# A two-layer decoder block on eight cores: order of the first loads and norms, and a new division of labour in the quantised linear stage

## The chip, the cores and the metric

One Trainium2 chip, all eight cores. Each core takes one of four batch rows and computes all 512 tokens of it up to the first quantised linear layer; from there on it keeps its own half (256 tokens), so that two cores share a batch row. There is no traffic between cores. The metric is device time of the slowest core, in microseconds; lower is better. Engines are named as in the profile: PE (matmul), PEld (weight load), DVE (vector), ACT (scalar/activation), POOL (gpsimd), SP (the queue that issues the loads).

## The reference

For x of shape (4, 512, 512), in float32:

```
x = x + attn_ffn(layernorm(x))            # 2 layers: retention attention with decay and group norm, then gelu FFN 512-2048-512
x = x + expert(layernorm(x))              # two SmoothQuant int8 linears, weights = fside (512x512) and ctx (512x256)
x = x + mlp(layernorm(x))                 # router top-2 weight, a routed and a shared silu MLP

def smooth_quant_linear(x, w):            # x [T, D], w [O, D]
    s   = sqrt(max(colmax|x|, EPS) / max(colmax|w|, EPS)); s = max(s, EPS)
    xs, ws = x / s, w * s
    x_scale = max(rowmax|xs|, EPS) / 127;  w_scale = max(rowmax|ws|, EPS) / 127
    x_q = clip(round(xs / x_scale), -127, 127);  w_q = clip(round(ws / w_scale), -127, 127)
    return x_q @ w_q.T * x_scale * w_scale.T
expert: h = smooth_quant_linear(x, fside); a = silu(h[:, :256]) * h[:, 256:]; return smooth_quant_linear(a, ctx)
```

## The kernel before

Almost all of the time is PE work on float32 split in a high and a low part (`split_product`, lines 205 to 212, three matmuls for one product). Every engine runs its own hand-written list of work; the lists meet only in named semaphores, of which each `wait_ge` names one. A layer has an attention stage and an FFN stage of eight items each; an item is one 128-column chunk of heads (or 512 of the FFN) for one half of the tokens. `ITEMS` fixes the order: chunk 0 half 0, chunk 1 half 0, chunk 0 half 1, and so on. So the first two items (n = 0 and 1) need only tokens 0 to 255 of x, and the third needs the second half.

**The start.** SP issues the loads in this order: x rows 0 to 127, x rows 128 to 255, the key and value part of the first weight chunk (`raw_kv`), its query and gate part (`raw_in0`), decays, the second weight chunk (`load_in(1)`, semaphore `raw_in1`, 1 MB), five small ones (stacked identity, two pieces of the causal mask, router, own half), then the second half of x (`x_loaded2`, 512 KB), two output-weight chunks and the bias rows. All of them go to one hardware queue. DVE computes mean and variance of the first half (`input_stats`, `input_var`), POOL raises to the power -1/2 (`input_pow`), DVE writes the normalised rows (`input_rows`), PE turns them. The input norm and the first layer's norm are folded in one (`in_both`); `input_resid` then scales x itself with the first norm alone, so that it can serve as the residual. For the second half, DVE runs `input_resid` of the first half and `input_stats` in item 0 ahead of masking the scores, `input_var` behind it, `input_rows` in item 1 (line 1331, behind the state sum) and `input_resid` in item 2. PE turns the second half in item 1 (`ln_turn`, line 343), behind `values(0)` and the key turn.

**The quantised stage, first linear.** The normalised x stands in `q_x` (rows) and turned in PSUM banks 0, 1, 4, 5. DVE finds the column maxima and the smoothing factors S_ and its reciprocal RS. Then, before the change:
- ACT scales two of the four turned tiles of x by RS, DVE the other two (line 1524); PE turns them back to rows (line 670) in banks 3, 6, 7, 0.
- PE spreads S_ over a row in bank 2 (line 665). DVE multiplies |W| by that row and takes row maxima in one instruction (line 1528, four of them); POOL multiplies the turned W by S_ (line 1837); PE turns W back.
- DVE: W's row scales, then four row maxima of x from PSUM (line 1533), then x's row scales.
- ACT rounds W (adding 1.5 * 2^23, line 1063, four) and then x (line 1067, three), DVE rounds the fourth x tile (line 1536). The magic number is subtracted by POOL (three W tiles, line 1841, two x tiles, line 1844) and DVE (lines 1539, 1541, 1546); the result is bf16.
- PE turns the integers (lines 692, 707), DVE clips them (lines 1544 and 1553, two each) and PE runs the 16 matmuls (line 717). DVE scales the result (line 1561), ACT takes silu (line 1073), DVE multiplies (line 1565), and the second linear begins.
- ACT also picks this core's half of the residual (line 1059, `x2_second`) and POOL adds it (line 1848); that is needed only at the end of the second linear. `keep_running` matmuls (line 634) compute nothing.

## Time and profile before

| | us |
|---|---|
| median of 3 runs | 516.25 |
| lowest, highest | 513.65, 566.95 |
| the profiled execution, whole | 513.76 |
| its span on the slowest core (3) | 512.0 |
| spans of the eight cores | 510.6 to 512.0 |
| PE busy, share of the span | 494.6, 97% |
| quantised stage, last FFN product to first MLP product | 385.5 to 429.6 |

The span runs from a core's first to its last instruction; 1.76 us of the profiled execution lie around it. In the timelines quoted below each row is start, duration, engine, source line, operation, output <- inputs, shape and count, and in brackets the idle time ahead of it with what ended it. A row with a count covers several instructions in a row.

### The profile page before, as it was taken

What the parts mean: (1) busy time and instruction counts of PE and PEld (TensorE: products, weight loads), DVE (VectorE), ACT (ScalarE), POOL (GpSimd) and SP (SyncE); (2) the same over time, 40 slices, a digit from 0 to 9 for tenths busy, and PEclk for the clock granted to TensorE, in tenths of its full rate; (3) what the DMA queues carried; (4) which work ended last, traced back from release to release, by engine and by line L of the source; (5) the groups of instructions that cost most, each with busy time, mean ns of one, the idle gap of its engine ahead of it and who ended that gap; (6) DMA issues with size and microseconds to landing.
All of it is one profiled execution on the core that took longest, in us unless ns stands there. A gap on an engine that the chain in (4) does not pass through costs nothing.

```text
span 512.0 us, 8799 instructions; the slowest of 8 cores (510.6 to 512.0 us)
## 1 busy us (share of the span) xinstructions
PE 494.6 (97%) x3506; PEld 436.0 (85%) x3506; DVE 356.1 (70%) x580; ACT 209.6 (41%) x396; POOL 238.7 (47%) x176
## 2 busy tenths in 40 slices
PE   6989999999999999999999999999998989999997
PEld 2889999998999998999999888999985446999996
DVE  5886767678575183866676776397497984788883
ACT  3465545573243223555554643244331631343320
POOL 1145732772563254337527734632554602664751
PEclk9999999999999999999999999999999999999999
DMA  7603204414224001042025483212023000153521
GB/s 218 222 2 124 83 1 127 149 56 164 84 83 120 4 15 68 1 109 99 2 68 179 141 271 125 82 64 103 0 84 123 1 2 0 55 194 123 205 84 41
DMA packets 10616, 47.07 MB, mean 92 GB/s; under 512 B 1744, under 2 KB 2128, under 8 KB 6352
## 3 DMA queue, kind: packets, MB, share of 16 engines
q1 hardware_dynamic: 10288, 46.42, 27.6%
q8 instruction: 28, 0.46, 0.4%
q10 hardware_dynamic: 288, 0.09, 0.1%
q14 instruction: 12, 0.10, 0.1%
HBM read 45.99 MB, written 0.52 MB: 91 GB/s over the span
## 4 chain that ended last, share of the span: by engine, by line
PE 78%; DVE 8%; issue 6%; POOL 4%; DMA 2%; ACT 1%; SPq 0%; POOLq 0%; DVEq 0%
PE bank L210 22%; PE bank L212 21%; PE bank L211 21%; PE bank L420 2%; PE bank L463 2%; DMA raw_in<-wa_attn_dram 2%; PE bank L447 1%; PE bank L343 1%; POOL ffn_hidden L1718 1%; PE bank L407 1%; PE bank L391 1%; PE bank L450 1%; PE bank L472 1%; POOL y_rstd L1722 1%; POOL rstd L1727 1%
## 5 line engine op out<-in xcount | busy, mean ns | idle before, releaser
L210 PE MATMUL bank<-x_turned,w_in 128*128 128x256 f32 x528 | 152.4, 289 | 0.9 <-issue 0.4
L212 PE MATMUL bank<-x_turned,w_in 128*128 128x256 f32 x528 | 149.3, 283 | 0.0
L211 PE MATMUL bank<-x_turned,w_in 128*128 128x256 f32 x528 | 149.3, 283 | 0.0
L210 PEld LDWEIGHTS bank<-x_turned,w_in 128*128 128x128 f32 x528 | 100.9, 191 | 5.9 <-DVE w_in L1140 1.8
L1718 POOL TENSOR_TENSOR ffn_hidden<-hidden,one 128x512 fp32r<-128x512 f32 x41 | 51.5, 1259 | 107.3 <-ACT hidden L1025 69.4
L211 PEld LDWEIGHTS bank<-x_turned,w_in 128*128 128x128 f32 x528 | 101.1, 191 | 0.4
L212 PEld LDWEIGHTS bank<-x_turned,w_in 128*128 128x128 f32 x528 | 101.0, 191 | 0.0
L1140 DVE TENSOR_TENSOR ffn_hidden<-hidden,ffn_hidden 128x512 fp32r<-128x512 f32 x41 | 56.9, 1394 | 48.7 <-POOL ffn_hidden L1718 48.7
L210 PE MATMUL bank<-w_out,ffn_hidden 128*128 128x512 f32 x164 | 64.8, 395 | 0.0
L211 PE MATMUL bank<-w_out,ffn_hidden 128*128 128x512 f32 x164 | 64.1, 391 | 0.0
L212 PE MATMUL bank<-w_out,ffn_hidden 128*128 128x512 f32 x164 | 63.9, 390 | 0.0
L1750 POOL TENSOR_TENSOR w_in<-raw_in,w_in 128x1024 fp32r<-128x1024 f32 x23 | 59.8, 2601 | 1.5
L1025 ACT ACTIVATE hidden<-bank,params 128x256 f32<-128x256 f32 x64 | 30.2, 474 | 68.4 <-PE bank L212 68.2
L1140 DVE TENSOR_TENSOR w_in<-raw_in,w_in 128x1024 fp32r<-128x1024 f32 x25 | 47.0, 1883 | 2.5 <-ACT w_in L871 1.2
L1718 POOL TENSOR_TENSOR w_in<-raw_in,one 128x1024 fp32r<-128x1024 f32 x23 | 44.4, 1929 | 7.0 <-PE bank L212 4.8
L887 ACT ACTIVATE w_out<-raw_out 128x1024 fp32r<-128x1024 f32 (+2 forms) x25 | 29.9, 1195 | 23.7 <-PE bank L212 23.7
L210 PE MATMUL bank<-w_in,x_turned 128*128 128x256 f32 x128 | 37.1, 290 | 0.9 <-DVE x_turned L1140 0.8
L1140 DVE TENSOR_TENSOR w_out<-raw_out,w_out 128x1024 fp32r<-128x1024 f32 (+2 forms) x27 | 36.4, 1355 | 2.1 <-ACT w_out L887 1.8
L212 PEld LDWEIGHTS bank<-w_out,ffn_hidden 128*128 128x128 f32 x164 | 30.8, 188 | 6.7
L212 PE MATMUL bank<-w_in,x_turned 128*128 128x256 f32 x128 | 36.2, 283 | 0.0
L211 PE MATMUL bank<-w_in,x_turned 128*128 128x256 f32 x128 | 36.2, 283 | 0.0
L210 PEld LDWEIGHTS bank<-w_out,ffn_hidden 128*128 128x128 f32 x164 | 30.9, 188 | 6.0 <-issue 0.4
(235 smaller groups left out, 905.6 us busy)
## 6 DMA issues: line engine op xcount, KB each, us to landing
raw_in<-wa_mlp_dram SPq DMA_DIRECT2D x9, 1024.0 KB, 7.4
raw_in<-wa_ffn_dram SPq DMA_DIRECT2D x8, 1024.0 KB, 9.6
raw_out<-wb_ffn_dram SPq DMA_DIRECT2D x8, 1024.0 KB, 7.3
raw_in<-wa_attn_dram SPq DMA_DIRECT2D x7, 1024.0 KB, 6.8
raw_out<-wb_mlp_dram SPq DMA_DIRECT2D x9, 512.0 KB, 5.2
raw_out<-wb_attn_dram SPq DMA_DIRECT2D x8, 256.0 KB, 4.2
raw_in<-wa_attn_dram SPq DMA_DIRECT2D x2, 512.0 KB, 8.7
quant_area_attn<-quant_w_dram SPq DMA_DIRECT2D x1, 1024.0 KB, 6.7
```

The costliest lines, as they stand in the source:

```text
L210: pe.matmul(out_, wh, vh, start=start, stop=False)
L211: pe.matmul(out_, wh, vl, start=False, stop=False)
L212: return pe.matmul(out_, wl, vh, start=False, stop=stop)
L343: mm = pe.transpose(bank[banks[k // 2]][:, at_ + t * P:at_ + (t + 1) * P], xn[:, t, k * P:(k + 1) * P], ident[:, :])
L391: mm = pe.transpose(bank[0][:, t * P:(t + 1) * P], krow[:, n % 2, t, :], ident[:, :])
L420: mm = pe.matmul(bank[2 + r][:, j * HALF:HALF + j * P], kT[rows, n % 2, kp, keys], qT[rows, n % 2, qp, rest], start=(kp, qp) == (0, 0), st ...
L463: mm = pe.matmul(y_bank(n)[:, at_:at_ + HEAD], yT[:, r, t * P:(t + 1) * P], centre[:, :], start=True, stop=True)
L887: act.activation(WB[:, g % 2, 0, 0:n], rawB[:, g % 2, 0:n], ACT.Copy).then_inc(s["wb_hi"], 1)
L1025: act.activation(hid[:, ft, :], bank[ft][:, 0:HALF], ACT.Gelu_apprx_tanh, bias=b1[:, l * CHUNKS + c, ft:ft + 1]).then_inc(s["f_gelu"], 1)
L1140: return dve.tensor_tensor(dst, full, f(hi), ALU.subtract)
L1718: return pool.tensor_tensor(hi, full, one[:, 0:1].to_broadcast([P, n]), ALU.mult)
L1750: pool.tensor_tensor(WA[:, g % 2, 1, 0:WSPLIT], rawA[:, g % 2, 0:WSPLIT], f(WA[:, g % 2, 0, 0:WSPLIT]), ALU.subtract).then_inc(s["wa_lo_fi ...
```

## The change

1. SP: a wait on `raw_in0` ahead of the five small loads and the second half of x; a wait on `raw_in1` ahead of the output weights, bias rows and all later loads.
2. Start, DVE: in item 0 the order becomes `input_stats`, `input_var`, masks, `input_rows` (all for the second half); `input_resid` of the first half moves to item 1, behind `k_low`. Small buffers get a column for each of the four tiles. `input_pow` on POOL stays in its place.
3. Quantised stage: PE first spreads RS over bank 3, then S_ over bank 2, both behind `qs_rs`. ACT writes |x| over `x0` ahead of that. DVE takes x's row maxima from |x| times the RS row, in the same fused instruction as W's, ahead of W's. ACT scales all four turned tiles of x. PE turns back x tiles 1 to 3, then W, then x tile 0 (whose bank holds the RS row until DVE is done).
4. ACT rounds all four x tiles, then W tiles 0 and 1; DVE rounds W tiles 3 and 2. Integers: POOL x 1, 2, 3 and W 0; ACT x 0 and W 1 (line of its own, bias -1.5 * 2^23); DVE W 3 and 2. `x2_second` on ACT moves behind `qr_copied`.
5. PE turns the x integers first (banks 6, 7), then W's; the fillers are counted anew; DVE clips x, then W. The matmuls of the first two row tiles run k = 0, 1 first and k = 2, 3 once the second W clip is there.

The core of the diff:

```diff
@@ sync
             load_in(1)
+            sp.wait_ge(s["raw_in0"], 16)
             for dst, src in ((ident2[:, :], consts[:, P:P + HEAD]), (mask[:, 0:HALF], consts[:, P + HEAD:P + HEAD + HALF]),
...
             sp.dma_start(X[:, HT:TT, :], x_rows[:, HT:TT, :]).then_inc(s["x_loaded2"], 16)
+            sp.wait_ge(s["raw_in1"], 16)
             load_out(0)
@@ tensor, quant_first
                 keep_running(bank[2], 12)
-                pe.wait_ge(s["qs_s"], 1)
+                pe.wait_ge(s["qs_rs"], 1)
+                for k in range(KT):
+                    mm = pe.matmul(bank[BACK_BANKS[0]][:, k * P:(k + 1) * P], qs[:, RS, k:k + 1].to_broadcast([P, P]), ident[:, :], start=True, stop=True)
+                mm.then_inc(s["qs_row"], 1)
...
-                for k in (0, 2, 1, 3):
-                    pe.wait_ge(s["qx_scaled_dve" if k >= 2 else "qx_scaled"], k % 2 + 1)
-                    for t in range(TT):
+                for k in range(KT):
+                    pe.wait_ge(s["qx_scaled"], k + 1)
+                    for t in range(1, TT):
...
+                pe.wait_ge(s["qx_max"], TT)
+                for k in range(KT):
+                    mm = pe.transpose(bank[BACK_BANKS[0]][:, k * P:(k + 1) * P], q_sT[:, k, 0:P], ident[:, :])
+                mm.then_inc(s["qx_back"], 1)
+                pe.wait_ge(s["qx_round"], 1)
+                keep_running(bank[INT_BANKS[0]], 4)
...
+                for t in (1, 2, 3, 0):
+                    pe.wait_ge(*((s["qx_int_pool"], t) if t else (s["q_int_act"], 1)))
...
+                for t in (0, 3, 2, 1):
+                    pe.wait_ge(*((s["qw_int_pool"], 1), (s["q_int_act"], 2), (s["qw_int"], 2), (s["qw_int"], 1))[t])
...
-                keep_running(bank[7], 5)
+                keep_running(bank[0], 4)
                 pe.wait_ge(s["qx_clip"], 2)
-                pe.wait_ge(s["qw_clip"], 2)
                 pe.wait_ge(s["qr_copied"], 1)
-                for t in range(TT):
+                for kp in range(2):
+                    pe.wait_ge(s["qw_clip"], kp + 1)
+                    for t in range(HT):
+                        for k in range(2 * kp, 2 * kp + 2):
...
@@ scalar, quant_first
+                act.wait_ge(s["b2_added"], 3 * LAYERS)
+                for t in range(TT):
+                    act.wait_ge(s["qn_rows"], max(1, t))
+                    act.activation(x0[:, t, :], q_x[:, t, :], ACT.Abs).then_inc(s["x_abs"], 1)
                 act.wait_ge(s["qs_rs"], 1)
-                for k in range(2):
+                for k in range(KT):
...
-                act.wait_ge(s["qx_back"], TT)
-                act.activation(q_sT[:, HT:TT, :], X[:, HT:TT, :], ACT.Copy, scale=own[:, 1:2]).then_inc(s["x2_second"], 1)
+                act.wait_ge(s["qx_recip"], 1)
+                for place, t in enumerate((1, 2, 3, 0)):
+                    act.wait_ge(s["qx_back"], place + 1)
...
                 act.wait_ge(s["qw_recip"], 1)
-                for t in range(TT):
+                for t in range(2):
...
+                act.wait_ge(s["qx_round"], TT)
+                act.activation(q_xint[:, 0, :], q_x[:, 0, :], ACT.Identity, scale=1.0, bias=minus_magic[:, 0:1]).then_inc(s["q_int_act"], 1)
+                act.wait_ge(s["qw_round"], 2)
+                act.activation(q_wint[:, 1, :], qw_rows[1][:, 1, :], ACT.Identity, scale=1.0, bias=minus_magic[:, 0:1]).then_inc(s["q_int_act"], 1)
                 act.wait_ge(s["qr_row"], 1)
                 act.activation(q_row[:, 0:QI], bank[5][:, 0:QI], ACT.Copy).then_inc(s["qr_copied"], 1)
+                act.wait_ge(s["qx_back"], TT)
+                act.activation(q_sT[:, HT:TT, :], X[:, HT:TT, :], ACT.Copy, scale=own[:, 1:2]).then_inc(s["x2_second"], 1)
@@ vector, attn_item
                 if n == 1:
                     sum_state(0)
-                    input_rows(HT, resid(1), range(HT))
...
+                if n == 1:
+                    for t in range(HT):
+                        input_resid(t, X, (t,))
...
                 if n == 0:
-                    for t in range(HT):
-                        input_resid(t, X, (t,))
                     dve.wait_ge(s["x_loaded2"], 16)
-                    input_stats(HT, resid(1), range(HT))
+                    input_stats(HT, X, range(HT, TT))
+                    input_var(HT, range(HT, TT))
                     dve.wait_ge(s["masks_loaded"], 16 * MASKS)
...
                 if n == 0:
-                    input_var(HT, range(HT))
+                    input_rows(HT, X, range(HT, TT))
@@ vector, quant_first
-                for k in range(2, KT):
-                    dve.tensor_scalar(q_sT[:, k, :], bank[QUANT_BANKS[k]][:, :], qs[:, RS, k:k + 1], None, ALU.mult).then_inc(s["qx_scaled_dve"], 1)
                 dve.wait_ge(s["qs_row"], 1)
+                dve.wait_ge(s["x_abs"], TT)
+                for t in range(TT):
+                    dve.tensor_tensor_reduce(out=x0[:, t, :], in0=x0[:, t, :], in1=bank[BACK_BANKS[0]][:, :], scale=1.0, scalar=0.0,
+                                             op0=ALU.mult, op1=ALU.max, accum_out=qs[:, XM, t:t + 1]).then_inc(s["qx_max"], 1)
+                row_scales(1, "qx", TT, XM, XS, XR)
+                dve.wait_ge(s["qs_row"], 2)
...
-                for t in range(TT):
-                    dve.wait_ge(s["qx_back"], t + 1)
-                    dve.tensor_reduce(qs[:, XM, t:t + 1], bank[BACK_BANKS[t]][:, :], AX.X, ALU.max, apply_absolute_value=True).then_inc(s["qx_max"], 1)
-                row_scales(1, "qx", TT, XM, XS, XR)
...
+                for t in (3, 2):
+                    dve.wait_ge(s["qw_back"], t + 1)
+                    dve.tensor_scalar(qw_rows[1][:, t, :], bank[W_BACK_BANKS[t]][:, :], qs[:, WR, t:t + 1], MAGIC,
+                                      ALU.mult, ALU.add).then_inc(s["q_round_dve"], 1)
```

## Rows read from the trace of the kernel before

**Rows 1.** The page: engine totals, and the granted TensorE clock in 40 slices.
```profile
PE 494.6 (97%) x3506; PEld 436.0 (85%) x3506; DVE 356.1 (70%) x580; ACT 209.6 (41%) x396; POOL 238.7 (47%) x176
...
PEclk9999999999999999999999999999999999999999
```
**Rows 2.** The chain that ended last, in order of time, the start: start, us, what.
```profile
1.65 8.31 DMA raw_in<-wa_attn_dram
...
21.29 1.34 DVE resid L1255 x2
...
28.02 1.80 DVE x_rows L1248 x2
```
**Rows 3.** Timeline of PE, core 3, from 22 to 37 us.
```profile
27.46 0.36 PE L447 MATMUL bank<-attn_work 128*128 128x256 f32 x1 [0.37 <-DVE state_sum L1304]
...
29.87 1.09 PE L343 MATMUL bank<-ident,x_rows 128*128 128x128 f32 x8 [0.92 <-DVE x_rows L1248]
```
**Rows 4.** Timeline of SP's issues, core 3.
```profile
3.69 0.54 SPq L304 DMA_DIRECT2D ident_stacked<-consts_dram  x1
...
7.98 0.74 SPq L305 DMA_DIRECT2D resid<-x_rows_dram  x1
```
**Rows 5.** Loads of the first 40 us by line: count, KB each, median us to landing.
```profile
raw_in<-wa_attn_dram SPq DMA_DIRECT2D x2, 512.0 KB, 8.7
...
resid<-x_rows_dram SPq DMA_DIRECT2D x2, 256.0 KB, 4.9
resid<-x_rows_dram SPq DMA_DIRECT2D x1, 512.0 KB, 9.5
```
**Rows 6.** Timelines of core 6, 8 to 36 us: ACT, then DVE.
```profile
15.44 1.06 ACT L936 ACTIVATE w_in<-raw_in 128x1024 fp32r<-128x1024 f32 x1 [2.87 <-DMA raw_in<-wa_attn_dram]
...
32.83 0.64 ACT L887 ACTIVATE w_out<-raw_out 128x512 fp32r<-128x512 f32 x1
...
16.53 1.23 DVE L1140 TENSOR_TENSOR w_in<-raw_in,w_in 128x1024 fp32r<-128x1024 f32 x1 [2.43 <-ACT w_in L936]
```
**Rows 7.** Timeline of core 3, all engines, 385 to 440 us: up to the roundings.
```profile
392.37 1.16 PE L665 MATMUL bank<-ident,quant_scales 128*128 128x128 f32 x8 [0.28 <-DVE quant_scales L1504]
392.39 4.03 POOL L1837 TENSOR_TENSOR quant_w_turned<-quant_w_turned,quant_scales 128x512 f32<-128x512 f32 x4 [0.28 <-DVE quant_scales L1504]
...
393.89 0.68 DVE L1528 CUSTOM_DVE_ANT_0 quant_area_attn<-quant_area_attn,bank 128x512 f32<-128x512 f32 x1
...
396.43 0.17 DVE L1511 TENSOR_SCALAR quant_scales<-quant_scales 128x4 f32<-128x4 f32 x1
...
396.73 2.45 DVE L1533 TENSOR_REDUCE quant_scales<-bank 128x1 f32<-128x512 f32 x4
396.91 2.79 ACT L1063 ACTIVATE quant_area_attn<-bank,magic,quant_scales 128x512 f32<-128x512 f32 x4 [0.44 <-DVE quant_scales L1513]
```
**Rows 8.** The same timeline, from the x roundings to the products.
```profile
400.07 0.75 DVE L1536 TENSOR_SCALAR quant_area_attn<-bank,quant_scales 128x512 f32<-128x512 f32 x1
...
400.74 0.42 DVE L1539 TENSOR_SCALAR quant_area_h<-quant_area_attn 128x512 bf16<-128x512 f32 x1
...
400.93 2.31 POOL L1844 TENSOR_TENSOR quant_area_h<-quant_area_attn,magic 128x512 bf16<-128x512 f32 x2
...
401.07 1.26 DVE L1541 TENSOR_SCALAR quant_area_h<-quant_area_attn 128x512 bf16<-128x512 f32 x1
...
402.26 1.27 DVE L1544 TENSOR_SCALAR quant_area_h<-bank 128x1024 bf16<-128x1024 bf16 x2
...
402.84 1.28 ACT L1073 ACT_TABLE_LOAD   x1
...
405.59 3.63 PE L717 MATMUL bank<-quant_area_h 128*128 128x512 bf16 x16 [0.19 <-DVE quant_area_h L1553]
...
406.75 0.48 DVE L1561 SCALAR_TENSOR_TENSOR quant_area_xt<-bank,quant_scales,hidden 128x256 f32<-128x256 f32 x1 [0.34 <-PE bank L717]
```
**Rows 9.** The same timeline: the last product of the first linear's gate.
```profile
409.66 1.05 DVE L1565 SCALAR_TENSOR_TENSOR quant_area_attn<-bank,quant_scales,quant_area_attn 128x256 f32<-128x256 f32 x2
```

More of the change, by code:

```diff
@@ L131, in decoder_kernel @@
         magic = sb("magic", [P, 1], f32)
+        minus_magic = sb("minus_magic", [P, 1], f32)
         stats = sb("stats", [P, HT, 6], f32)
-        mv = sb("mean_var", [P, HT, 2], f32)
+        mv = sb("mean_var", [P, TT, 2], f32)
         ve = sb("var_eps", [P, HT], f32)
         rstd = sb("rstd", [P, HT], f32)
-        in_var = sb("in_var_eps", [P, 2, HT], f32)
-        in_rstd = sb("in_rstd", [P, 2, HT], f32)
-        in_recip = sb("in_recip", [P, HT], f32)
-        in_both = sb("in_both", [P, HT], f32)
+        in_var = sb("in_var_eps", [P, 2, TT], f32)
+        in_rstd = sb("in_rstd", [P, 2, TT], f32)
+        in_recip = sb("in_recip", [P, TT], f32)
+        in_both = sb("in_both", [P, TT], f32)
         table_pull = sb("table_pull", [P, 1], f32)
@@ L1345, in attn_item @@
                     state_low(0)
+                if n == 1:
+                    for t in range(HT):
+                        input_resid(t, X, (t,))
                 if n == 2:
-                    input_resid(HT, resid(1), range(HT))
+                    input_resid(HT, X, range(HT, TT))
                 if i == 0:
@@ L1550, in quant_first @@
                 dve.tensor_tensor(qw_inv[:, KT:KT + 2], qw_inv[:, KT:KT + 2], qs[:, WS, 2:4], ALU.mult).then_inc(s["qs_up_known"], 1)
-                for kp in range(2):
-                    dve.wait_ge(s["qx_turned"], kp + 1)
-                    dve.tensor_scalar(q_xT[:, 2 * kp:2 * kp + 2, :], tiles(bank[BACK_BANKS[kp]].bitcast(bf16)[:, :], 2), QMAX, -QMAX, ALU.min, ALU.max).then_inc(s["qx_clip"], 1)
-                dve.wait_ge(s["qs_up_known"], 4)
-                dve.tensor_scalar(qs[:, FLOOR, 2:4], qs[:, FLOOR, 2:4], QEPS, None, ALU.mult).then_inc(s["qs_up_known"], 1)
                 dve.wait_ge(s["qr_copied"], 1)
                 for t in range(TT + 1):
+                    if t == 3:
+                        dve.wait_ge(s["qs_up_known"], 4)
+                        dve.tensor_scalar(qs[:, FLOOR, 2:4], qs[:, FLOOR, 2:4], QEPS, None, ALU.mult).then_inc(s["qs_up_known"], 1)
                     if t < TT:
@@ L1781, in attn_item @@
                 if n == 0:
-                    input_pow(HT, range(HT))
+                    input_pow(HT, range(HT, TT))
                 if i == NI - 1:
```

90 lines of the change are left out of this document (41 added, 49 removed).

## The prediction

> **What bounds the kernel now.** I read the page first: PE is busy for 97% of the span at a granted clock of 1.0 (2.4 GHz) throughout [rows 1]. Most of the span is PE work that this change leaves alone, so an edit counts only where PE waits. Then the chain of waits in order of time, which says where the end is set by something else. It leaves PE in three kinds of place: the first 30 us, the changes of stage in the two layers (untouched here), and the quantised stage. I then read the timelines of the two that the change touches.
>
> In the start of core 3 the chain runs from the landing of the key and value weights at 9.96 (1.65 + 8.31), and from 19.6 to 29.8 it lies on DVE's list: residual rows, statistics, masks, x rows [rows 2]. PE pays twice: 0.37 us ahead of `values(0)` and 0.92 us ahead of turning the second half [rows 3]. From there to 100 us the chain is PE alone, so what is gained at 30 us reaches the end, if nothing else takes it up. On core 6 the weights of the second chunk arrive late instead: ACT waits 2.87 us for them and DVE 2.43 us [rows 6]; seven of the eight cores show such a wait. Core 3, the slowest, doesn't.
>
> In the quantised stage no engine is full. The chain goes through DVE: fused maxima of W, maxima of x, a rounding, integers, clips, until the products start at 405.59 [rows 7, 8].
>
> **Part 1, order of loads (core 3).** Of the two 512 KB weight loads, the median is 8.7 us and the first took 8.31 [rows 2, 5], so the second took 9.1 and `raw_in0` lands at about 2.1 + 9.1 = 11.2. SP waits until then. The five small issues took 7.98 - 3.69 = 4.3 us [rows 4], so the second half of x is issued at up to 15.5 in place of 7.98, and at about 13.9 if each takes the 0.54 of the first [rows 4]. Its landing is between 4.9 us (a 256 KB load on an emptier queue) and 9.5 us (what it took behind 2 MB of others) [rows 5]. By then only the small ones stand ahead of it, so I take 5, near the first: it lands at 19 to 20.5. DVE wants it at 21.29, now that `input_resid` no longer stands ahead of the statistics [rows 2]. Behind SP's two waits stand also the output weights, bias rows and third weight chunk. The first of them is used at 32.83 [rows 6], which leaves more than 10 us. So: cost 0, cover about 1 us, the thinnest of this change. The benefit, an earlier `raw_in1`, is bounded by 0 and the 2.43 us of DVE idle on core 6 [rows 6]. On core 3 it is nothing, since ACT did not wait there; I take 0 for the slowest core.
>
> The Trainium skill, page "DMA: Bandwidth & Descriptors", section "Queues, rings and completion order", says that on each DMA engine descriptors are consumed in ring order. By that, loads issued later cannot delay `raw_in1` from inside the same core's ring, and the reorder gives 0 also on core 6; the sum stays what it is.
>
> **Part 2, statistics (core 3).** What leaves DVE's list between 21.29 and the state sum is `input_resid`, 1.34 us [rows 2]. `input_var` only moves up past the two masks. What enters is `input_rows`, which ran behind the state sum and took 29.82 - 27.24 = 2.58 us there, from the state sum that released `values(0)` [rows 3] to the end of the x rows [rows 2]: 0.78 for the tiny `in_both` and 0.9 for each tile, beside a busy POOL. In its new place POOL is idle for part of it; without POOL the least is 1.1 us (a 128x512 rounding in SBUF took 0.42 to bf16 [rows 8], f32 a little more). So the state sum moves by -1.34 + 1.1 = -0.2 to -1.34 + 2.58 = +1.2. I take +0.4: rows at 0.8 each and `in_both` at 0.15. `values(0)` and the key turn slip with it, from 27.46 to 27.9. The turn of the second half had waited 0.92 us for its rows [rows 3]; now the rows are there 2 us before and it follows at once: 29.87 + 0.4 - 0.92 = 29.35. **Gain 0.5 us**, with ends at a loss of 0.3 and a gain of 1.1. The moved residual, again 1.34 us, now stands behind `k_low` of item 1; between there and the split of the turned second half DVE had to wait for the turn and for ACT's affine anyway, which covers about 0.9 of it. The other 0.4 us delay that split, and behind it are queued the masks of item 1. PE has the scores, the gate and the first products of item 2 in between, so I cost it at nothing; without that cover it would take back 0.4.
>
> **Part 3, quantised stage, up to both row scales.** RS is there 0.2 us after S_, so PE starts the RS row at 392.55 and takes 1.16 us for it [rows 7], to 393.7. DVE no longer scales two tiles of x, so its first fused maximum starts at 393.7, against 393.89. Four fused ones take (396.43 - 393.89) = 2.54 us, to 396.25; the tiny row scales then wait for POOL's last W tile at 392.39 + 4.03 = 396.42 and are done at 396.8, when ACT began W's roundings before (396.91) [rows 7]. Now it begins x's. |x| on ACT costs nothing: its rows are there before the maxima and the root that lead to RS, and ACT's list has nothing else until RS. ACT's two more scaled tiles (0.65 us each) end at 395.1 and the turned-back tiles are there by 396. DVE then has four fused maxima for W, 2.54 us, where four reductions for x took 2.45 [rows 7]; POOL subtracts at that time as before, so the tiny scales take as long: W's are there at 400.1, as x's were. So the two sides have changed places and nothing is gained yet: 0.0.
>
> **Part 4, roundings to products.** Before, from 400.07 to 405.59, DVE did a rounding (0.67), three integers (0.33, 1.18 beside POOL, 0.4), four clips (2.5) and four tiny ones: 5.5 us in one row [rows 8]. After, three lists end at the same place. ACT: W tiles 0 and 1, 0.70 each (2.79 for four [rows 7]), to 401.5; then x integer tile 0. The trace has no such instruction; half of a 1.06 us copy of 1024 columns [rows 6] is 0.53, a rounding from PSUM is 0.70; I take 0.6: 402.1. PE turns that tile: 402.35. DVE: two roundings, 0.65 to 0.75 each, to 401.5, two integers by 402.4, then four clips at 0.62 = 2.5 us: 404.9. PE: W's four tiles turned to 403.35, spread of W's scales 0.58 (half of 1.16), four fillers at 0.22 (3.63 / 16 [rows 8]): 404.8. The first half of the products needs only three clips (404.3), so PE's list decides: products start at 404.8, 0.8 us earlier. The first result takes six products in place of four, 0.45 more, so it is at 406.4 against 406.75 [rows 8]; the others come 0.8 us earlier.
>
> A step that moved: `x2_second`, 1.1 us, now stands on ACT between the scale row (404.25) and the silu table, 1.28 us [rows 8]: 406.65. The first silu waits for DVE until 406.85. Cover 0.2 us. DVE then has eight instructions of 0.4 to 0.45: the last starts at 409.65, against 409.66 + 1.05 - 0.48 = 410.23 [rows 9]. **Gain 0.6 us.** POOL's residual sum moves to 405.4 to 407.75, while the second linear's root is due at 412: hidden.
>
> What DVE pays beside POOL is open: the same subtraction took 0.42 alone and 1.26 beside POOL [rows 8]. The Trainium skill, page "GPSIMD Engine Reference", section "Specifications", says the SBUF interface is shared with VectorE, with contention for instructions in a two-port mode or with two SBUF inputs. The trace agrees for the first kind (0.42 against 1.26). By it the new fused maximum, with one input in PSUM, stays free of it, as W's was.
>
> **The sum.** 513.76 - 0.5 - 0.6 = 512.66; I say 512.6. It is made against the profiled execution; its 513.76 lies 2.5 below the median of the three runs, 0.1 above the lowest.
>
> **Rivals.**
> 1. *The new wait on x's second half decides the start* (slower). If issues are as slow as before and landing takes 9.5 us, it lands at 25.0; statistics, masks and scores of item 0 on DVE wait 3.7 us. It decides from a landing at 21.29 + 0.5 = 21.8. Price 3.7 - 0.5: 513.76 + 3.2 - 0.6 = 516.4. For it: the two waits put 4.3 us of issues behind 11.2. Against: the 9.5 us were spent behind loads that are done by then.
> 2. *The held-back loads do free `raw_in1`*, on all cores, and core 3's early wait is a chance of one execution: DVE's list begins up to 2 us earlier, 512.6 - 1.8 = 510.8. For it: the wait of core 6 and six others. Against: core 3's late landing at 9.96 is untouched.
> 3. *The quantised stage gives nothing*: ACT's list (two roundings, two integers, copy, table) or DVE's beside POOL takes back the 0.6, as each comes within 0.2 to 0.5 us of PE's: 513.76 - 0.5 = 513.3, and 514.0 if DVE's two integers cost 1.26 each in place of 0.45 (1.6 more, of which 0.8 eats the lead of PE's list). For it: POOL subtracts W tile 0 from 400.8 to 401.8, next to DVE's first. Against: it has only that one tile left by then, where it had two.
> 4. *Neither part reaches the end*: the later stages of the first layer take up the start's gain by their own waits, and rival 3 holds: 513.8. For it: the chain of waits turns to the engines beside PE at each change of stage. Against: what it shows between is PE alone, which passes a shift on.
>
> **Chances.** Forecast 0.52 (511.8 to 513.1); rival 1 0.13; rival 2 0.12; rival 3 0.13; rival 4 0.10. The range 510.2 to 516.6 holds rivals 2 and 1, and also the 2.5 us by which runs of one kernel differed. About 2%, 10 us, is what a measurement of this kernel can tell from no change, and no case reaches it: faster 0.01, same 0.97, slower 0.02, the last for a stall longer than I can bound.
>
> **What would show it.** Right: no wait of DVE's statistics on the load of x's second half; PE's 0.92 us ahead of turning the second half gone and about 0.7 us more ahead of `values(0)`; x's roundings on ACT beginning at the same distance from the stage's start as W's did (11.4 us after 385.5); products 19.3 us after it, against 20.1; last gate product 24.1, against 24.7; no ACT idle ahead of the first silu. Wrong: a wait on `resid` at the statistics (rival 1); `raw_in1` landing over 1 us earlier on cores like 6 (rival 2); DVE's integers over 1 us each, or ACT's silu waiting for its table (rival 3). What would upset the whole: a granted clock under 1.0 in the stage, as fewer fillers are there while PE waits for the last W tile.

## The result, and the profile after

The changed kernel takes 513.33 us (median of 22 runs, 511.99 to 566.7), the kernel before 515.78 us in the same measurement. The ratio is 0.9963, with a 95% interval of 0.9947 to 0.9979: 1.9 us less, inside 2%. (The medians lie 2.45 us apart, since the runs of the kernel before fall in two groups and their median in the upper one; see below.) The forecast was 512.6 us and "within 2%", its own band 511.8 to 513.1. The comparisons leave out executions in which a whole die was throttled.

The profiled execution took 513.77 us. Its spans by core:

```profile
core 0: 509.8 us, clock 1.000
core 1: 512.0 us, clock 0.997
core 2: 509.2 us, clock 1.000
...
die 1 (median of its cores): 509.6 us, clock 1.000
```

Seven cores take 509.2 to 510.7 us, where before all eight took 510.6 to 512.0. The eighth, core 1, sets the time, and its mean clock is 0.997: in this one execution its 512.0 us are as long as those of the slowest core before. Its start, in the timeline of PE and ACT (start, duration, engine, line, what, and in brackets the idle time before and what ended it):

```profile
9.08 2.32 PE L836 MATMUL bank<-warm 128*128 128x512 bf16 x10
13.04 0.36 PE L211 MATMUL bank<-w_in,x_turned 128*128 128x256 f32 x1 [1.64 <-DVE x_turned L1163]
```

```profile
9.51 1.06 ACT L884 ACTIVATE w_in<-raw_in 128x1024 fp32r<-128x1024 f32 x1 [6.36 <-DMA raw_in<-wa_attn_dram]
13.44 1.06 ACT L949 ACTIVATE w_in<-raw_in 128x1024 fp32r<-128x1024 f32 x1
18.03 0.38 ACT L953 ACTIVATE k_rows<-bank 128x256 f32<-128x256 f32 x1 [3.53 <-PE bank L213]
```

and in the table of windows (busy time of PE, PEld, DVE, ACT, POOL; then the granted clock; then the DMA share and GB/s):

```profile
12.00:14.00 2.00, 0.94 (x6) 0.77 (x6) 1.93 (x5) 1.90 (x3) 0.00 (x0) 1.00 0.65 196
14.00:15.00 1.00, 0.89 (x5) 0.93 (x6) 1.00 (x1) 0.50 (x1) 0.00 (x0) 0.67 0.58 57
15.00:17.00 2.00, 2.00 (x11) 2.00 (x11) 1.23 (x2) 0.00 (x0) 0.00 (x0) 0.50 0.91 276
17.00:18.00 1.00, 1.00 (x8) 1.00 (x7) 0.00 (x0) 0.00 (x0) 0.00 (x0) 0.62 1.05 352
```

The weights landed late, the throwaway matmuls had ended at 11.40, PE stood idle for 1.64 us, and 1.3 us behind its next matmul the granted clock fell to the 1.2 GHz level, from about 14.3 to 17.75. The forecast has nothing like this.

The waits of [rows 3], on the same core:

```profile
29.13 0.36 PE L450 MATMUL bank<-attn_work 128*128 128x256 f32 x1 [1.03 <-DVE state_sum L1327]
...
30.07 0.41 PE L394 MATMUL bank<-ident,k_rows 128*128 128x128 f32 x2
30.31 1.04 PE L346 MATMUL bank<-ident,x_rows 128*128 128x128 f32 x8
```

The wait of 0.92 us ahead of turning the second half is gone (on all cores); the one ahead of `values(0)` went from 0.37 on core 3 (0.25 to 0.27 on the others) to 1.03 here (0.50 to 1.29 on six others), where 1.07 was forecast. DVE's rows, now ahead of the state sum, cost what was assumed (0.8 each and 0.15):

```profile
25.68 0.16 DVE L1268 TENSOR_TENSOR in_both<-in_rstd 128x2 f32<-128x2 f32 x1
25.88 1.70 DVE L1271 TENSOR_SCALAR x_rows<-resid,mean_var,in_both 128x512 f32<-128x512 f32 x2
```

The quantised stage of core 1 answers to [rows 7, 8, 9]. Its first throwaway matmul (L637) starts at 386.17; on core 3 before, the same one started at 385.31. Distances below are from it.

```profile
397.71 2.78 ACT L1078 ACTIVATE quant_area_attn<-bank,magic,quant_scales 128x512 f32<-128x512 f32 x4 [1.87 <-DVE quant_scales L1537]
402.22 0.72 ACT L1086 ACTIVATE quant_area_h<-quant_area_attn,minus_magic 128x512 bf16<-128x512 f32 x1
406.25 1.28 ACT L1095 ACT_TABLE_LOAD   x1
407.59 0.81 ACT L1095 ACTIVATE quant_area_attn<-quant_area_xt 128x256 f32<-128x256 f32 x2
```

```profile
402.29 1.10 DVE L1566 TENSOR_SCALAR quant_area_h<-quant_area_attn 128x512 bf16<-128x512 f32 x2
404.52 1.28 DVE L1572 TENSOR_SCALAR quant_area_h<-bank 128x1024 bf16<-128x1024 bf16 x2
407.07 0.88 DVE L1584 SCALAR_TENSOR_TENSOR quant_area_xt<-bank,quant_scales,hidden 128x256 f32<-128x256 f32 x2 [1.00 <-PE bank L724]
409.68 1.06 DVE L1588 SCALAR_TENSOR_TENSOR quant_area_attn<-bank,quant_scales,quant_area_attn 128x256 f32<-128x256 f32 x2
```

```profile
404.62 1.03 PE L637 MATMUL bank<-ident_bf 128*128 128x512 bf16 x4
405.48 1.89 PE L724 MATMUL bank<-quant_area_h 128*128 128x512 bf16 x8
```

Here products start at 19.31 (20.28 before; some cores show 0.22 more in either kernel, where the record of the first product is missing), the last gate product at 24.09 (24.92 before), and the first product of the next stage at 43.45 (44.30 before). The last figure is within 0.03 us of these two on all eight cores of every kernel that has this part as after or as before. So the stage gives 0.85 us.

### The profile page after: what moved, and what is told of

Same layout as the page of the kernel before. It is cut to its first block, busy times and chain, and to the rows that moved or that the text cites. A ratio compares the mean times of both kernels' runs of the same rounds, so it can differ in the third digit from the quotient of the medians.

```text
span 512.0 us, 8822 instructions; the slowest of 8 cores (509.2 to 512.0 us)
## 1 busy us (share of the span) xinstructions
PE 495.0 (97%) x3511; PEld 438.2 (86%) x3511; DVE 352.5 (69%) x583; ACT 213.4 (42%) x403; POOL 237.5 (46%) x175
## 4 chain that ended last, share of the span: by engine, by line
PE 78%; DVE 7%; issue 6%; POOL 5%; DMA 2%; ACT 2%; SPq 0%; POOLq 0%; DVEq 0%
PE bank L211 22%; PE bank L212 21%; PE bank L213 21%; PE bank L423 2%; PE bank L466 2%; PE bank L450 2%; DMA raw_in<-wa_attn_dram 2%; POOL ffn_hidden L1741 1%; PE bank L346 1%; PE bank L410 1%; PE bank L453 1%; PE bank L394 1%; PE bank L475 1%; POOL y_rstd L1745 1%; POOL rstd L1750 1%
## 5 line engine op out<-in xcount | busy, mean ns | idle before, releaser
L211 PE MATMUL bank<-w_in,x_turned 128*128 128x256 f32 x128 | 37.9, 296 | 1.8 <-DVE x_turned L1163 1.6
L212 PE MATMUL bank<-w_in,x_turned 128*128 128x256 f32 x128 | 36.9, 289 | 0.0
L213 PE MATMUL bank<-w_in,x_turned 128*128 128x256 f32 x128 | 36.9, 289 | 0.0
## 6 DMA issues: line engine op xcount, KB each, us to landing
raw_out<-wb_mlp_dram SPq DMA_DIRECT2D x9, 512.0 KB, 4.6
raw_in<-wa_attn_dram SPq DMA_DIRECT2D x2, 512.0 KB, 8.3
```

Source lines behind the costliest of these rows:

```text
L211: pe.matmul(out_, wh, vh, start=start, stop=False)
L212: pe.matmul(out_, wh, vl, start=False, stop=False)
L213: return pe.matmul(out_, wl, vh, start=False, stop=stop)
```

## The experiments

Every execution comes with the span and mean clock of each core, and these show more than the median does. **Before**, 96 executions on four chips fall into two groups: 53 have a core with a mean clock of 0.993 or, once, 0.990 (65 of 768 core spans, 514.0 us each, 3.1 more than the other cores) and take 515.8 us on the mean; the other 43 take 513.4. The one profiled belongs to the second. So each kernel is judged by three numbers: its ratio; its *level*, the mean span of all cores at a clock of 0.9985 or more (510.84 to 510.92 before on the four chips; its standard error is about 0.05 us), which is what the additive terms of a sum should move; and how many executions had a core below 0.9985.

| kernel | ratio [95%] | level, against before | executions with a core below |
|---|---|---|---|
| changed, first measurement | 0.9963 [0.9947, 0.9979] | 509.74, so -1.1 to -1.2 | 8 of 19 |
| loads_only | 0.9992 [0.9966, 1.0018] | -0.33 | 5 of 12 |
| stats_only | 0.9969 [0.9952, 0.9987] | -0.48 | 0 of 11 |
| quant_only | 0.9991 [0.9969, 1.0013] | -0.72 | 9 of 12 |
| no_waits | 0.9954 [0.9935, 0.9974] | -1.25 | 3 of 12 |
| before_filled | 0.9965 [0.9949, 0.9980] | -0.01 | 0 of 12 |
| second_wait_only | 0.9944 [0.9924, 0.9965] | -1.30 | 0 of 8 |
| warm15 | 0.9954 [0.9931, 0.9977] | -0.88 | 2 of 8 |
| changed_again | 0.9950 [0.9929, 0.9971] | -1.41 | 0 of 8 |
| no_fillers | 0.9957 [0.9931, 0.9982] | -1.47 | 4 of 9 |
| combined | 0.9947 [0.9924, 0.9970] | -1.22 | 0 of 8 |
| no_split | 0.9965 [0.9943, 0.9987] | -1.05 | 3 of 10 |
| x_half_first | 0.9961 [0.9943, 0.9978] | -1.21 | 2 of 12 |

### Each part alone

**loads_only**: the kernel before and

```diff
+            sp.wait_ge(s["raw_in0"], 16)
             for dst, src in (... five small constants):
...
             sp.dma_start(X[:, HT:TT, :], x_rows[:, HT:TT, :]).then_inc(s["x_loaded2"], 16)
+            sp.wait_ge(s["raw_in1"], 16)
             load_out(0)
```

> The kernel before with nothing but the two waits in SP's list of loads (small constants and x's second half behind the first query weights, output weights and bias rows behind the second chunk). The prediction's theory: nothing, ratio 1.000 (within 0.1%, 0.5 us), since the slowest core has no wait on the second weight chunk. Rival 2 (the held-back loads free the second chunk on all cores): ACT's wait ahead of that chunk's copies, 1.75 to 2.87 us on seven cores before, shrinks by 0.5 to 1.5 us on most cores and the ratio is 0.997 to 0.999 (0.5 to 1.5 us less). Rival 1 (x's second half late): DVE's statistics of the second half wait for it; here the residual rows stand ahead of them, so it would show as a wait at those, and the ratio would be over 1.000.

ACT's wait for the second weight chunk, the mean of eight cores in the profiled execution, went from 2.13 to 1.07 us, and its copy started 1.1 us earlier; core 6, for example (2.87 in [rows 6]):

```profile
13.42 1.06 ACT L938 ACTIVATE w_in<-raw_in 128x1024 fp32r<-128x1024 f32 x1 [1.43 <-DMA raw_in<-wa_attn_dram]
```

So the mechanism of rival 2 is there, though the size rests on one execution of each kernel. Over all profiles the mean wait is 1.07 to 1.47 us in the six kernels with the first of the two waits and the loads in this order, and 1.64 to 2.13 in the seven without it, so that it takes 0.2 to 1 us off. At the end 0.33 us of it are left in the level, less than the 0.5 to 1.5 expected, and the ratio alone can't tell, as the group at 0.993 is still there (10 of 96 core spans).

**stats_only**: the kernel before and the new order of DVE's list, of which this is the core (`input_resid` moves from ahead of it to item 1):

```diff
-                    input_stats(HT, resid(1), range(HT))
+                    input_stats(HT, X, range(HT, TT))
+                    input_var(HT, range(HT, TT))
...
                 if n == 0:
-                    input_var(HT, range(HT))
+                    input_rows(HT, X, range(HT, TT))
```

> The kernel before with nothing but the new order of DVE's statistics, rows and residual rows for the second half of x (and the enlarged buffers they need). Theory: 0.5 us less (ratio 0.999), PE's wait of 0.9 us ahead of the second half's turn gone and about 0.5 us more ahead of the first product with the values. If the gain of the start comes from the loads alone, PE's turn of the second half starts no earlier than before, on the mean over the eight cores (29.1 us), and the ratio is 1.000.

The level fell by 0.48 us, as the sum has it (0.5). PE's turn of the second half starts at 27.6 us on the mean of eight cores, against 29.2 before, part of which is that the weights of this execution came earlier. Counted from the landing of the weights, the sum has only one of two terms. In all kernels with the new order the turn comes earlier: by 1.06 us, counted from ACT's copy of the second weight chunk, on cores that wait for that chunk (13.17 in place of 14.23), and by 0.57 us, counted from the copy of the key and value weights, on cores like core 3 where those come late (19.31 in place of 19.88). And from the turn to the quantised stage every core takes 0.4 us longer: 355.8 to 356.0 us in place of 355.4 to 355.55, in all profiles but for two cores whose clock fell near the turn. The loss is at one place, PE's turn of the normed attention rows. Before, it did not wait (core 3, 6.15 us behind the turn); now it does (changed kernel, core 1, 6.54 us behind):

```profile
36.02 0.38 PE L472 MATMUL bank<-ident,y_rows 128*128 128x128 f32 x2
```

```profile
36.85 0.44 PE L475 MATMUL bank<-ident,y_rows 128*128 128x128 f32 x2 [0.28 <-DVE y_rows L1292]
```

Those rows stand on DVE behind the split of the second half, and the moved `input_resid` stands ahead of that split. Before (core 1) DVE began the split 1.81 us behind the turn, out of an idle time; now (changed kernel, core 1) it begins 2.32 us behind, right after the residual rows:

```profile
30.41 0.43 DVE L1197 CAST x_turned<-x_affine 128x512 fp32r<-128x512 f32 x1 [0.87 <-ACT x_affine L897]
```

```profile
31.72 1.00 DVE L1278 TENSOR_SCALAR resid<-resid,mean_var,in_rstd 128x512 f32<-128x512 f32 x2
32.63 0.43 DVE L1220 CAST x_turned<-x_affine 128x512 fp32r<-128x512 f32 x1
```

But the mean time fell by 1.7 us (514.68 to 512.97), since no execution of 11 had a core below full clock.

**quant_only**: the kernel before and all edits of the quantised stage.

> The kernel before with nothing but the quantised stage's changes. The prediction said 0.6 us less; the trace of the changed kernel has the stage 0.85 us shorter from its first filler to the first product behind it (43.44 against 44.30), and if that is additive the ratio is 0.9983 (0.85 us less). If the stage's gain depends on what the start does, or is taken up by the later wait for weights, the ratio is 0.999 to 1.000.

The level fell by 0.72 and the stage by 0.85 us, so the part is about additive. The group at 0.993 stayed (11 of 96 core spans), and here the profile caught one, core 7. Its PE, then its windows:

```profile
25.49 0.35 PE L448 MATMUL bank<-attn_work 128*128 128x256 f32 x1 [0.37 <-DVE state_sum L1325]
...
26.57 0.40 PE L392 MATMUL bank<-ident,k_rows 128*128 128x128 f32 x2
27.90 1.72 PE L344 MATMUL bank<-ident,x_rows 128*128 128x128 f32 x8 [0.93 <-DVE x_rows L1269]
```

```profile
26.00:28.00 2.00, 1.07 (x9) 0.78 (x8) 1.93 (x4) 1.23 (x4) 1.56 (x3) 1.00 0.00 0
28.00:29.00 1.00, 1.00 (x7) 1.00 (x8) 0.83 (x3) 0.14 (x1) 0.00 (x0) 0.61 0.00 0
29.00:32.00 3.00, 3.00 (x19) 2.88 (x20) 1.45 (x3) 1.63 (x5) 0.00 (x0) 0.50 0.00 0
32.00:35.00 3.00, 3.00 (x19) 2.88 (x18) 2.59 (x8) 1.56 (x4) 1.01 (x1) 0.50 0.00 0
35.00:36.00 1.00, 1.00 (x10) 1.00 (x10) 1.00 (x3) 0.10 (x1) 0.00 (x0) 0.98 0.06 16
```

This is the wait of 0.92 us of [rows 3], which I had priced as idle time and nothing else. Right behind it the clock falls to 0.50 and stays there for some 7 us (eight turns take 1.72 us in place of 1.09). All eight cores of the profiled executions of before and of quant_only have this wait (0.92 to 1.01); going by the mean clock, it falls on about one core in twelve.

**no_waits**: the changed kernel without SP's two waits.

> The changed kernel without the two waits in SP's list of loads (loads in the old order of issue, all else new). Theory (waits cost and bring nothing): the same time as the changed kernel, ratio to the kernel before 0.996 to 0.997. Rival 2: the waits carry 0.5 to 1 us of the gain, ratio 0.998, and ACT waits 2 to 2.9 us again ahead of the second chunk on most cores. A third possibility: the waits make x's rows and PE's warm-up matmuls early against the key and value weights, so that PE stands idle ahead of its first product and its clock falls to the 1.2 GHz level on some cores; then without them a core whose granted clock is 0.997 over the span is rarer than in the changed kernel (about half of the executions), and the time is lower.

The level is the sum of the other two parts (-0.48 - 0.72 = -1.20 against -1.25), and the ratio no worse than with the waits. SP's waits don't carry the gain.

### The clock

**before_filled** tests it with nothing moved: PE is given work in the wait.

```diff
+                    if n == 1:
+                        warm_up(bank[6], 4)
                     ln_turn(2 * l, 1, ATTN_LN_BANKS)
```

> The kernel before with four throwaway matmuls (0.22 us each, 0.9 together) on PE ahead of turning x's second half in the first layer, where PE waits 0.92 to 1.01 us for the rows on every core. Nothing else moves, so the rows come no earlier. Clock theory: in the kernel before, 20 of 256 core spans (one core in 18 of 32 executions) have a mean granted clock of 0.993 and are 3.1 us longer, because PE's clock falls to its 1.2 GHz level in that wait; with the wait filled this class is gone, and the mean time falls from 514.7 by 1.2 to 1.5 us (ratio 0.997), while cores at full clock keep their 510.8. Rival (the gain of the new order is only that the rows are earlier): the 0.993 class stays as common, ratio 1.000.

```profile
26.92 0.41 PE L391 MATMUL bank<-ident,k_rows 128*128 128x128 f32 x2
27.16 1.03 PE L825 MATMUL bank<-warm 128*128 128x512 bf16 x4
28.25 1.09 PE L343 MATMUL bank<-ident,x_rows 128*128 128x128 f32 x8
```

The level did not move (-0.01), the turn comes as late after `values(0)` as before, and yet the mean time fell from 514.86 to 513.24 us: 12 of 12 executions have no core below full clock. One line of throwaway matmuls gives a ratio of 0.9965, what the whole change gave in its first measurement. The rival is out.

**second_wait_only**, **warm15** and **changed_again** ask whether SP's waits make new falls, such as that of core 1 above. Their edits: the first of the two waits taken out; `warm_up(bank[0], 15)` in place of 10 ahead of the first product; none.

> The changed kernel without the first of SP's two waits: small constants and x's second half are issued at once, only output weights and bias rows wait for the second weight chunk. If what the waits give is the second chunk's earlier landing (ACT's wait for it 1.1 us on the mean with both waits alone, 2.1 us without), 1.5 MB less stands before it and the mean of the cores at full clock is 0.1 to 0.4 us under that of the version without waits (509.6); if it is the first wait that gives it, there is no difference from that version. Either way DVE's statistics of x's second half wait for no load.

> The changed kernel with 15 throwaway matmuls ahead of the first product in place of 10 (1.15 us more). Clock theory: the class of cores at 0.997 (10 of 152 core spans, 2.4 us longer, PE idle 1.64 us ahead of its first product in the profiled one) is gone or under 1 in 60. Price: on cores where the key and value weights land in time the first product is ready 0.0 to 0.3 us behind the tenth matmul, so it comes 0.8 to 1.1 us later there; what of it reaches the end is what PE does not wait for elsewhere: the mean of the cores at full clock rises by 0.3 to 1.0 us, and the time is no lower on the whole (ratio to the changed kernel 0.999 to 1.001). Rival: the 0.997 class has another cause and stays at 1 in 15.

> The changed kernel itself, on the same chip as the other runs of this call, to compare with. From its first measurement: 513.1 us median, mean of the cores at full clock 509.7, 7% of core spans at a clock of 0.997 or less. If both waits together cost something once the statistics stand ahead, the cores at full clock are 0.1 to 0.2 us above those of the version without waits (509.6), and the 0.997 class is more common than its 3 of 96.

second_wait_only and changed_again can't be told apart (512.05 and 512.06 us on the mean). ACT's wait for the second chunk is 1.76 us with the second wait alone and 1.70 with none, but 1.29 in changed_again (one execution each; the ranges over all profiles, above, say the same): it is the first wait that frees the chunk, and the expectation's first branch is out. warm15 lost 0.53 us of level and still had two cores of 64 below full clock, so it neither pays nor settles what makes those.

### Inside the quantised stage

**no_fillers**: the changed kernel and

```diff
                 scale_row(bank[5], range(QI // P))
-                keep_running(bank[0], 4)
                 pe.wait_ge(s["qx_clip"], 2)
```

> The changed kernel without the four throwaway matmuls (0.9 us) that stand on PE between the spread of W's scales and the products. The prediction's step: PE's list decides when the products start, 19.31 us behind the stage's first throwaway matmul on all cores. If so they start earlier, as far as the next list allows: the scale row's copy on ACT ends 0.28 us ahead of the products' present start, and the first of W's clips on DVE at about the same time, so the products start 0.2 to 0.3 us earlier (19.0 to 19.1), PE shows a wait there, and the first product of the next stage follows 0.1 to 0.3 us earlier (43.15 to 43.35 in place of 43.44). Rival: DVE's clips or ACT's copy decide already and nothing moves. If PE's idle time lets the clock fall, the stage is longer by over 1 us and the granted clock in it under 1.0.

Products start at 19.18, 0.13 earlier, and PE now waits 0.56 us for a clip: PE's list did decide, by that little. But the next stage is not earlier (43.43 against 43.45). The 0.13 us end at ACT, whose table load ends at 21.37; on core 1 (the stage's mark is 383.32):

```profile
403.41 1.28 ACT L1094 ACT_TABLE_LOAD   x1
404.71 0.72 ACT L1094 ACTIVATE quant_area_attn<-quant_area_xt 128x256 f32<-128x256 f32 x2
```

**combined** takes that limit away: the copy `x2_second` goes ahead of the scale row's copy, into ACT's idle 1.27 us, so that the table loads 1.0 us earlier (with the fillers and SP's first wait gone too).

> The changed kernel without the first of SP's two waits, without those four throwaway matmuls, and with the copy of the second residual half ahead of the scale row's copy on ACT (which idles 1.27 us there; the copy takes 1.14). Additive: ratio as with the second wait only (512.05 us mean) less what the missing matmuls give, 0.2 us, and nothing from the moved copy if the silus' table, which ends within 0.1 us of the first silu in the changed kernel, does not decide: 511.8 us, stage 43.15 to 43.35 us. If the table did decide, the moved copy gives up to 0.3 us more than the version without the throwaway matmuls: 42.9 to 43.1. If the clock falls in the stage it is slower, over 512.5.

The stage is 0.15 us *longer* (43.59). DVE and POOL show why; the same tiny DVE product took 0.15 us in the changed kernel:

```profile
402.84 1.38 DVE L1571 TENSOR_TENSOR quant_scales<-quant_scales,own_half 128x2 f32<-128x2 f32 x1
404.14 0.15 DVE L1572 TENSOR_TENSOR quant_scales<-quant_scales,own_half 128x2 f32<-128x2 f32 x1
```

```profile
401.85 2.35 POOL L1867 TENSOR_TENSOR x_affine<-x_affine,quant_area_xt 128x1024 f32<-128x1024 f32 x1 [1.95 <-ACT quant_area_xt L1088]
```

The earlier copy releases POOL's residual sum at 401.85, and the DVE product that comes next to it ends when POOL ends (404.20). DVE's first result then starts 21.06 us behind the stage's mark, against 20.76 in no_fillers. The Trainium skill, page "GPSIMD Engine Reference", section "Specifications", says that SBUF's interface is shared and names DVE instructions with two SBUF inputs as one of the two kinds that contend with POOL for SBUF. The trace agrees (1.38 against 0.15 us); the clips beside the same POOL instruction, which read PSUM, kept their 1.28 for two.

**no_split**: the changed kernel with the first linear's products tile by tile, behind both clips.

> The changed kernel with the first linear's products in the old order (all four steps of one tile after the other, behind both clips of W) in place of the first half of the sum behind the first clip. The second clip ends 0.3 to 0.35 us behind the products' present start, so by the prediction's step they start at 19.65 to 19.75 in place of 19.31, their first result comes as early as now (four products in place of six), the others 0.35 us later, and the stage is 0.3 to 0.4 us longer (43.75 to 43.85). Rival: DVE's list behind them (eight instructions of 0.42 to 0.45 us) decides and not the products: then it is at most 0.1 us longer.

Products start at 19.77 and the stage takes 43.78 us: 0.33 us of the stage's 0.85 come from splitting the sum so that its first half needs only the first clip. DVE's list does not hide it, as the rival had it.

### The late load

One profiled core of no_fillers shows another fall, which has nothing to do with that edit. Its DVE, PE and windows:

```profile
20.48 1.29 DVE L1244 BATCH_NORM_STATS2 stats<-resid 128x6 f32<-128x512 f32 x2 [1.50 <-DMA resid<-x_rows_dram]
```

```profile
27.39 0.35 PE L450 MATMUL bank<-attn_work 128*128 128x256 f32 x1 [2.07 <-DVE state_sum L1326]
```

```profile
27.00:28.00 1.00, 0.61 (x5) 0.64 (x6) 0.56 (x2) 0.70 (x3) 0.84 (x2) 1.00 0.00 0
28.00:31.00 3.00, 3.00 (x17) 3.00 (x17) 1.26 (x4) 1.67 (x4) 0.59 (x1) 0.50 0.00 0
31.00:32.00 1.00, 1.00 (x8) 0.94 (x7) 0.97 (x3) 0.22 (x1) 0.00 (x0) 0.79 0.00 0
```

This is rival 1 of the prediction in small: x's second half, issued at 13.19 behind the first wait, lands at 20.48, DVE waits 1.50 us, PE's wait ahead of `values(0)` becomes 2.07, and the clock falls. Of the 40 cores profiled with the new order and the first wait (the changed kernel twice, warm15, no_fillers, no_split) four wait for this load, 0.30 to 1.50 us; on the other three of them PE's wait is 1.29 to 1.60 us and the clock does not fall. Of the 32 with the new order and without it (stats_only, no_waits, second_wait_only, combined) none does. Cores below full clock: 17 of 54 executions with it, 3 of 39 without.

**x_half_first** moves that load ahead of the five constants and keeps both waits.

> The changed kernel with both of SP's waits, but with the load of x's second half issued right behind the first wait, ahead of the five small constants (2.2 us earlier, at about 11.0 in place of 13.2). In the changed kernel and its variants that keep the first wait, DVE's statistics wait 0.3 to 1.5 us for this load on 4 of 40 profiled cores, PE's wait ahead of the first product with the values then grows to 1.3 to 2.1 us, and 17 of 54 executions have a core at a clock of 0.997 or less; without the first wait 3 of 39 have one and no core waits for the load. If the late load is the cause, no profiled core waits for it here, the cores at full clock are 0.0 to 0.1 us faster than in the changed kernel, and at most 1 in 10 executions has a core at 0.997: mean time 512.0 to 512.3. If the first wait does its harm in another way (key and value weights late, x's rows early), cores at 0.997 stay at 1 in 20 and the mean is 512.6 to 513.3.

No core waits for the load any more (statistics at 19.1 to 20.3 on all eight). Two of 12 executions have a core below full clock, the level is 0.2 us above that of changed_again (another chip), and the mean is 512.57 us. It lies between the two expectations, and doesn't decide whether the late load makes most of these falls. No version beat the changed kernel by more than the measurement can tell.

## Why the prediction was right or wrong

The time came within 0.7 us of the forecast and inside its range, though just above its own band (511.8 to 513.1), and on the number of rival 3 (513.3), which quant_only and the shorter stage rule out. Of the measured 1.9 us the level has 1.1, which is what was forecast. The other 0.8 has a cause that the forecast didn't have: the clock that no longer falls behind PE's wait is worth 1.4 us on the mean of executions, of which the changed kernel's own falls took back about 0.6 in the first measurement (513.28 us on the mean of 19, 512.70 of the 11 without one).

- *Part 2, statistics: 0.5 us.* Measured 0.48 in the level. The first failing step is "Gain 0.5 us" as the whole worth of PE's wait: a wait of 0.92 us cost its 0.92 us of idle time in the profiled execution, and on one core in twelve 3.1 us more. A program on eight cores ends with its slowest, so one in twelve becomes 53 of 96 executions at 515.8 in place of 513.4 us. On the mean of executions this is 1.4 us, more than either part gave in the level. The profile before showed a clock of 1.0 throughout [rows 1]; it was one execution of the group without it. The 2.5 us between the profiled time and the median were in front of me, and I took them for spread.
- *Around values(0)*: the rows cost 0.16 and 0.85 each and the turn follows at once, as forecast; on cores like core 3 it comes 0.57 us earlier, forecast 0.52, on the others 1.06. The second failing step is "so I cost it at nothing" for the moved residual rows. They take back 0.4 us on every core, the amount that the prediction named for the case without cover: PE has enough work up to the turn of the normed attention rows, but those rows are queued on DVE behind the delayed split. So on cores like core 3, for which the 0.5 was worked out, it is under 0.2 us, on those that wait for the second chunk about 0.7, and that the level comes out at 0.48 is luck.
- *Part 1: "cost 0, cover about 1 us".* The failing step is "DVE wants it at 21.29". That was core 3, whose weights came late. In stats_only DVE gets there at 18.9 to 19.95. On the 40 cores profiled with the first wait the load is issued at 11.8 to 14.1 (forecast 13.9 to 15.5), takes 3.6 to 7.3 us (forecast 5) and lands at 16.3 to 20.6 (forecast 19 to 20.5), so on some cores there is no cover, and rival 1 occurs at 0.3 to 1.5 us on one core in ten. Its threshold, a landing at 21.8, was too late by about 2 us for the same reason. The benefit taken as 0 was 0.33 alone; beside the new order of statistics it can't be told from nothing (levels of -1.1 to -1.2, -1.41 and -1.21 with both waits, -1.25 and -1.30 without the first). The Trainium skill, page "DMA: Bandwidth & Descriptors", section "Queues, rings and completion order", speaks of the order in which descriptors are consumed. That this gives 0 for core 6 too was the prediction's own step, and the runs don't bear it out: with the later loads held back, ACT's wait there is 1.43 us in place of 2.87, and the mean of eight cores is lower in every profile, as given above.
- *Part 3, up to both row scales: 0.0.* Right. x's roundings begin 11.34 us after the stage's start, forecast 11.4. (That start, 385.5 in the prediction, is DVE's first residual addition, 386.37 on core 1 here and 0.2 behind the first throwaway matmul.)
- *Part 4: 0.6.* Mis-sized; it measured 0.85. Products start 19.1 us after the same start, forecast 19.3, and the last gate product 23.9, forecast 24.1: PE's last turns, the spread of W's scales and the throwaway matmuls were each 0.02 to 0.1 us shorter than their terms. The first result is therefore 0.55 us earlier in place of 0.35, and the rest of DVE's list took 3.2 us as assumed. The split products carry 0.33. "PE's list decides" holds, by 0.13 us. "Cover 0.2 us" for the silu table was none: table and first result end within 0.05 us of each other, and this caps what an earlier product could give. DVE's two integers took 1.10 us together, not over 1 us each; rival 3 (nothing from the stage) is out, and so is rival 4, since the level fell.
- *The sum.* 0.5 + 0.6 = 1.1 against a level lower by 1.1 to 1.2 (first measurement) and 1.41 (changed_again), and against 0.48 + 0.72 of the parts alone. A granted clock under 1.0 was named as what would upset the whole, for the quantised stage; no profile has it there. It came in the first 35 us, in the changed kernel and in quant_only, whose start is that of the kernel before.

## What to carry to other kernels

Before pricing a wait of PE, look at the clock and span of each core in every run, not only in the profiled one: a wait of under 1 us that all cores have can cost the slowest one 3 us in half of the executions, and filling it with matmuls that nobody reads is the cheapest experiment. When a load is held back, compare its landing with the time at which its reader will want it in the *new* order and on the earliest core. And an idle engine is not a free place for an instruction: moving a copy into a gap released POOL early and held DVE up. Where a moved instruction is costed at nothing because PE has work, look for the next rows that PE takes from that engine: here they came 0.4 us late.

## What the runs showed of the hardware

- PE's granted clock fell to the 1.2 GHz level in four of the profiled core spans, behind waits of 0.93 us (quant_only, with another wait of 0.37 some 2 us before), 1.64 (changed), 2.07 (no_fillers) and 2.42 us (no_split), and came back 3.4 us later, behind the first of them 6.8 us later. It did not fall behind 1.70 us (quant_only, core 1) and 1.60 us (warm15, core 0), so the length of a wait alone doesn't decide. A mean clock of 0.993 or less, which is what the first of these falls gives, is on 86 of 960 core spans of the three kernels in which every profiled core has the wait of 0.92 to 1.01 us, and on 2 of 936 in kernels where that wait is gone or filled. The Trainium skill, page "TensorE: Matmul & The Clock Gate", Part 1, says that the hardware that watches PE's activity runs free of the kernel's start, so that the point of a change varies between runs of one kernel. That agrees with the same wait making the clock fall on one core and not on its neighbours; the runs don't show what tells them apart.
- A 128x2 product on DVE took 1.38 us in place of 0.15 beside a 2.35 us POOL addition, and ended with it.
- Loads issued behind the second weight chunk's on the same queue delayed its landing (ACT's wait for it, the mean of eight cores, 1.64 to 2.13 us in the seven kernels that issue the constants and x's second half at once, against 1.07 to 1.47 in six that hold them back).
- The length of the quantised stage repeats within 0.03 us over cores, executions and chips, so that a step of 0.13 us can be read there from a single profile, while the start of the kernel varies by 2 us with the landing of its weights (first product at 11.2 to 13.5 us).
